# Two mixture-of-experts layers: the picks' weights and sums moved from gathers on the token side to accumulating scatters on the expert side

**Profile.** How to read it: one execution, slowest core, us unless ns; L and a number is a source line. 1 busy time by engine, 2 the same in 40 slices (tenths; PEclk the granted TensorE clock), 3 DMA queues, 4 the chain that set the end, 5 groups by cost and what they waited for, 6 DMA issues and landing times. The chain is left out here.

```text
span 2076.1 us, 38819 instructions
## 1 busy us (share of the span) xinstructions
PE 1464.4 (71%) x13394; PEld 1239.7 (60%) x13394; DVE 1088.6 (52%) x3452; ACT 590.4 (28%) x1444; POOL 598.5 (29%) x743
## 2 busy tenths in 40 slices
PE   0599786992979983662875556999941599898831
PEld 0599564772768882442764434777741588888720
DVE  8960444337323332552369954777257565565534
ACT  0000332110033331010477633666230033333300
POOL 6430000002333334870620021110110733333256
PEclk9999997995589997676998868999755599999965
DMA  0000001000089994442226685454010189999933
GB/s 27 1 1 1 16 0 34 23 16 3 1 267 319 321 308 131 103 116 74 62 98 255 271 295 153 155 175 129 1 42 9 69 289 322 313 327 308 304 110 110
DMA packets 147184, 288.43 MB, mean 139 GB/s; under 512 B 33144, under 2 KB 114484, under 8 KB 145012
## 3 DMA queue, kind: packets, MB, share of 16 engines
q1 hardware_dynamic: 122356, 250.82, 35.8%
q0 software_dynamic: 24704, 35.93, 6.2%
HBM read 216.17 MB, written 70.35 MB: 138 GB/s over the span
## 5 line engine op out<-in xcount | busy, mean ns | idle before, releaser
L1199 PE MATMUL ex_pg<-ex_xT,ex_w 128*128 128x128 f32 x1280 | 179.5, 284 | 48.0 <-DMA ex_w<-in_m_w 35.0
L1199 PEld LDWEIGHTS ex_pg<-ex_xT,ex_w 128*128 128x128 f32 x1280 | 158.4, 195 | 66.6 <-ACT ex_xT L1233 30.4
L1170 POOL DMA_INDIRECT ex_xg<-moe_rows,ex_idx x160 | 155.8, 974 | 127.4 <-POOL ex_idx L1167 126.7
L1741 PE MATMUL bi_ps<-bi_pos,bi_spread 64*32 64x128 f32 x4128 | 139.1, 290 | 65.1 <-ACT bi_spread L1751 49.8
L334 PE MATMUL s_ps<-s_x,s_q 64*64 64x32 f32 x1024 | 129.9, 311 | 73.0 <-DVEq L286 73.0
L334 PEld LDWEIGHTS s_ps<-s_x,s_q 64*64 64x64 f32 x1024 | 129.7, 222 | 73.0 <-DVEq L286 73.0
L1199 PE MATMUL ex_pl<-ex_xT,ex_w 128*128 128x128 f32 x1280 | 171.6, 278 | 0.0
L1741 PEld LDWEIGHTS bi_ps<-bi_pos,bi_spread 64*32 64x32 f32 x4128 | 120.1, 115 | 84.0 <-ACT bi_spread L1751 59.9
L1208 PE MATMUL ex_py<-ex_w,ex_mid 128*128 128x256 f32 x640 | 165.0, 380 | 1.0 <-DVE ex_mid L1297 0.6
L1199 PEld LDWEIGHTS ex_pl<-ex_xT,ex_w 128*128 128x128 f32 x1280 | 158.3, 195 | 0.0
L2170 ACT ACTIVATE a_pr<-a_sc,a_nm 128x257 f32<-128x257 f32 x256 | 115.6, 500 | 100.9 <-DVE a_nm L2126 100.6
(11 more groups left out here) (347 smaller groups left out, 2848.1 us busy)
## 6 DMA issues: line engine op xcount, KB each, us to landing
ex_w<-in_m_w SPq DMA_DIRECT2D x160, 771.0 KB, 5.9
a_bt<-attn_bias SPq DMA_DIRECT2D x64, 516.0 KB, 5.9
attn_bias<-bi_T SPq DMA_DIRECT2D x14, 2322.0 KB, 7.9
moe_y<-ex_y SPq DMA_DIRECT2D x160, 128.0 KB, 5.5
ex_xg<-moe_rows,ex_idx POOLq DMA_INDIRECT x160
attn_v<-pj_v SPq DMA_DIRECT2D x8, 274.1 KB
a_v<-attn_v SPq DMA_DIRECT2D x8, 272.0 KB, 7.2
moe_rows<-mi_tn SPq DMA_DIRECT2D x17, 128.0 KB, 1.7
```

The lines of the kernel that those rows point to most:

```text
L1170: nc.gpsimd.indirect_dma_start(xg[r][:], None, m.rows.rearrange("t p d -> (t p) d"), bass.IndirectOffsetOnAxis(idx[r][:], 0)).then_inc(x_i ...
L1199: last = nc.tensor.matmul(banks[q][:, 0, f * P:(f + 1) * P], up(r, c, f0 + f), xT[q][:, c], start=c == 0, stop=c == KC - 1)
L1741: last = nc.tensor.matmul(ps[s % 4][g * MB:(g + 1) * MB, i // 3, (i % 3) * NBK:(i % 3 + 1) * NBK], spread[s % 2][rw, c, i], pos[rw, table, ...
```

**Starting point.**

- median of 3 runs: 2078.4 us
- the profiled execution, its own time: 2077.95 us
- its span in the profile: 2076.1 us
- granted TensorE clock, mean: 0.848 of full
- busy: PE, DVE, POOL, ACT: 71%, 52%, 29%, 28%
- moved by DMA: 288.43 MB

**Reference program.**

```
h[t] = h[t] + sum over picks of  w[t, e] * (W2[e] @ act(W1[e] @ norm(h)[t] + b1[e]) + b2[e])
```

**Modification.**

**Tables.** The layer's DRAM table of token rows gets 128 spare rows at its end (`m.table`). `m.y` goes; two new DRAM tables `m.sums[0]` and `m.sums[1]` have a row for each token and spare rows (2304 rows of 1 KB each in both layers). In the routing phase POOL sets a tile `zero` of 128 x 4608 to zero, and SP stores it over both tables and 128 rows of it over the spare rows.

**Routing.** The weights are computed ahead of the wait for the ranks, and `ratio`, each pick's weight divided by its token's number plus one. `hot_t` gets a second half: ACT writes `ratio` times the first half, one instruction per pick and token tile (72 and 68). The product gives 2M columns: the token's number plus one, and the pick's weight. DVE turns them into `idcols` (empty slots get a spare row, each partition its own) and `wcols` once the products are done, and `comb`'s readers wait behind that. `gslot` goes.

**Experts.** ACT's eviction multiplies each row by its weight. The store on SP goes. POOL's loop is written out: the copy of the indices goes, and seven tiles behind the gather it issues an indirect DMA that adds the tile's 128 rows to the rows of their tokens in DRAM, even tiles in one table, odd ones in the other. It waits for the eviction, and for the landing of the tile two before it, since tiles of the same table may hold the same token. At the end POOL waits for all.

**Collecting.** The gathers go. The first layer's collecting loads, for each image, its 258 rows of either table (two plain DMAs of 258 KB, issued by POOL, 86 partitions); the second's loads them for two token tiles (two of 256 KB, issued by SP, three groups deep). DVE adds them in two instructions per image or group.

```diff
@@ routing_phase
+            G.memset(zero[:], 0.0).then_inc(zeroed, 1)
+            sp.wait_ge(zeroed, 1)
+            for q in range(2):
+                sp.dma_start(m.sums[q].rearrange("(p n) d -> p (n d)", p=P), zero[:]).then_inc(cleared, 16)
+            sp.dma_start(m.table[NT * TS:], zero[:, 0:D]).then_inc(cleared, 16)
+            sp.wait_ge(cleared, 16 * 3)
...
+            dve.wait_ge(ids_ps, 1)
+            V.tensor_copy(wcols[:], pid[:, 0, M:2 * M])
+            own(V.tensor_scalar(lost[:], pid[:, 0, 0:M], 0.0, spare[:], ALU.is_equal, ALU.mult))
+            own(V.scalar_tensor_tensor(idcols[:], pid[:, 0, 0:M], -1.0, lost[:], ALU.add, ALU.add))
...
-            act.wait_ge(ids_ps, 1)
-            nc.scalar.activation(idcols[:], pid[:, 0, 0:M], ACT.Copy).then_inc(ids_ready, 1)
+            for t in range(NT):
+                act.wait_ge(hot_odd if t % 2 else hot_even, t // 2 + 1)
+                for k in range(K):
+                    last = nc.scalar.activation(hot_t[:, t, k, 1], hot_t[:, t, k, 0], ACT.Copy, scale=ratio[:, t, k:k + 1])
+                last.then_inc(hot_w, 1)
...
-                    last = nc.tensor.matmul(pid[:, 0, 0:M], hot_p[:, t, k], hot_t[:, t, k],
+                    last = nc.tensor.matmul(pid[:, 0, 0:2 * M], hot_p[:, t, k], hot_t[:, t, k].rearrange("p z m -> p (z m)"),
@@ experts_phase
-            def store(i, r):
-                t = R * i + r
-                sp.wait_ge(y_ready, t + 1)
-                sp.dma_start(m.y[bass.ds(t * ETILE, ETILE)], y[r][:]).then_inc(y_out[r], 16)
...
+            LAG = 7
+            def gather(t):
                 free(pool, xt_ps, t - 3)
-                nc.gpsimd.tensor_copy(idx[r][:], idcols[:, bass.ds(t, 1)]).then_inc(idx_ready, 1)
...
+                nc.gpsimd.indirect_dma_start(xg[t % R][:], None, m.table,
+                                             bass.IndirectOffsetOnAxis(idcols[:, t:t + 1], 0)).then_inc(x_in[t % R], 16)
+            def scatter(t):
+                pool.wait_ge(y_ready, t + 1)
+                if t >= 2:
+                    pool.wait_ge(y_out[(t - 2) % R], 16 * ((t - 2) // R + 1))
+                nc.gpsimd.indirect_dma_start(m.sums[t % 2], bass.IndirectOffsetOnAxis(idcols[:, t:t + 1], 0), y[t % R][:], None,
+                                             compute_op=ALU.add).then_inc(y_out[t % R], 16)
+            for t in range(M + LAG):
+                if t < M:
+                    gather(t)
+                if t >= LAG:
+                    scatter(t - LAG)
...
-                A_(y[r][:], py[q][:, 0, 0:D], ACT.Copy).then_inc(y_ready, 1)
+                A_(y[r][:], py[q][:, 0, 0:D], ACT.Copy, scale=wcols[:, t:t + 1]).then_inc(y_ready, 1)
@@ Combine (first layer)
+        for b in range(B):
+            if b >= 2:
+                pool.wait_ge(self.added, b - 1)
+            for z in range(2):
+                self.nc.gpsimd.dma_start(self.yg[b % 2][:, z], self.m.sums[z][b * SP:(b + 1) * SP].rearrange(
+                    "(u p) d -> p u d", p=TS)).then_inc(self.y_in[b % 2], 16)
...
+        own(self.nc.vector.tensor_tensor(rows, rows, self.yg[q][:, 0], ALU.add))
+        self.nc.vector.tensor_tensor(rows, rows, self.yg[q][:, 1], ALU.add).then_inc(self.added, 1)
@@ output_phase (second layer), SP
+            for g in range(R):
+                load(g)
+            for g in range(B + 1):
+                sp.wait_ge(added, g + 1)
...
+                if g + R <= B:
+                    load(g + R)
```

More of the change, by code:

```diff
@@ L624, in __init__ @@
         self.A = {k[3:]: v for k, v in A.items() if k.startswith(f"m{n}_")}
-        self.rows = nc.dram_tensor(f"moe{n}_rows", (self.NT, self.TS, D), F32).ap()
-        self.y = nc.dram_tensor(f"moe{n}_y", (self.M * ETILE, D), F32).ap()
+        self.NR = -(-(self.NT * self.TS + ETILE) // P) * P
+        self.table = nc.dram_tensor(f"moe{n}_rows", (self.NT * self.TS + ETILE, D), F32).ap()
+        self.rows = self.table[0:self.NT * self.TS].rearrange("(t p) d -> t p d", p=self.TS)
+        self.sums = [nc.dram_tensor(f"moe{n}_sum{q}", (self.NR, D), F32).ap() for q in range(2)]
 def moe0_input_phase(nc, h, ident, m, lg):
@@ L992, in _ @@
             dve.sem_inc(mask_ready, 1)
+            V.tensor_tensor(ex[:], top[:], top[:, :, 0:1].to_broadcast([TS, NT, K]), ALU.subtract)
+            V.tensor_tensor(work[:], lg[:], per_expert(top[:, :, 0]), ALU.subtract).then_inc(lg_shift, 1)
+            dve.wait_ge(ex_ready, 1)
+            if m.first:
+                own(V.tensor_reduce(ssum[:, 0], work[:], AX.X, ALU.add))
+                own(V.reciprocal(ssum[:, 0], ssum[:, 0]))
+                own(V.tensor_tensor(ex[:], ex[:], ssum[:, 0].unsqueeze(2).to_broadcast([TS, NT, K]), ALU.mult))
+                own(V.tensor_reduce(ssum[:, 1], ex[:], AX.X, ALU.add))
+                own(V.tensor_scalar(ssum[:, 1], ssum[:, 1], 1e-20, None, ALU.add))
+            else:
+                own(V.tensor_reduce(ssum[:, 1], ex[:], AX.X, ALU.add))
+            own(V.reciprocal(ssum[:, 1], ssum[:, 1]))
+            own(V.tensor_tensor(wts[:], ex[:], ssum[:, 1].unsqueeze(2).to_broadcast([TS, NT, K]), ALU.mult))
+            own(V.reciprocal(ratio[:], tok[:].unsqueeze(2).to_broadcast([TS, NT, K])))
+            own(V.tensor_tensor(ratio[:], ratio[:], wts[:], ALU.mult))
             dve.wait_ge(rank_ps, 1)
@@ L1111, in experts_phase @@
         w = [sb(f"w{r}", [P, WC]) for r in range(R)]
-        idx = [sb(f"idx{r}", [ETILE, 1], U32) for r in range(R)]
         xg = [sb(f"xg{r}", [ETILE, D]) for r in range(R)]
@@ L1261, in _ @@
             four_tiles(0, first=True)
-            with act.Fori(1, NI - 1) as i:
+            for i in range(1, NI - 1):
                 four_tiles(i)
@@ L1327, in add @@
-    def add(self, dve, own, b, q, h):
-        for u in range(IT):
-            t, r = b * IT + u, q * IT + u
-            dve.wait_ge(self.y_in[r], (b - q) * (8 * self.K) + 16 * self.K)
-            for k in range(self.K):
-                ins = self.nc.vector.scalar_tensor_tensor(h[:, t, :], self.yg[r][:, k], self.wts[:, t, k:k + 1], h[:, t, :],
-                                                          ALU.mult, ALU.add)
-                if k < self.K - 1:
-                    own(ins)
-                else:
-                    ins.then_inc(self.added, 1)
@@ L1341, in output_phase, with __init__, loads @@
-def output_phase(nc, h, ident, m, wts, gslot, comb, out):
-    R, T, K = 6, m.NT, m.K
+    OWN = 1
+    def __init__(self, nc, ph, m):
+        self.nc, self.m = nc, m
+        self.yg = [ph.sb(f"yg{q}", [TS, 2, IT, D]) for q in range(2)]
+        self.y_in = [ph.sem(f"y_in{q}") for q in range(2)]
+        self.added = ph.sem("added")
+    def loads(self, pool):
+        for b in range(B):
[4 more added lines that the diff above has]
+                    "(u p) d -> p u d", p=TS)).then_inc(self.y_in[b % 2], 16)
@@ L1344, in output_phase @@
+    def add(self, dve, own, b, q, h):
+        rows = h[:, bass.ds(b * IT, IT), :] if not isinstance(b, int) else h[:, b * IT:b * IT + IT, :]
+        dve.wait_ge(self.y_in[q], (b - q) * 16 + 32)
+        own(self.nc.vector.tensor_tensor(rows, rows, self.yg[q][:, 0], ALU.add))
+        self.nc.vector.tensor_tensor(rows, rows, self.yg[q][:, 1], ALU.add).then_inc(self.added, 1)
+def output_phase(nc, h, ident, m, comb, out):
+    R, T = 3, m.NT
     with Phase(nc, "out") as ph:
-        yg = [ph.sb(f"yg{r}", [RT, K, D]) for r in range(R)]
+        yg = [ph.sb(f"yg{r}", [RT, 2, UT, D]) for r in range(R)]
@@ L1548, in _ @@
                 nc.gpsimd.memset(v[q][:], 1.0).then_inc(v_ones, 1)
-            comb.gathers(pool)
+            comb.loads(pool)
         @block.vector
@@ L1579, in step @@
                 last.then_inc(v_ready, 1)
-            pairs(own.loop(B // 2 - 2, 2 * (norm.OWN + comb.OWN * (m.K - 1)), first=1), step)
+            pairs(own.loop(B // 2 - 2, 2 * (norm.OWN + comb.OWN), first=1), step)
         @block.scalar
```

157 lines of the change are left out of this document (52 added, 105 removed).

**After the run.** New time over old: 0.990, so faster.

The changed kernel takes **2057.58 us** (median of 9 runs, 2050.84 to 2060.66) against 2078.4 (median of 9, 2067.01 to 2084.31): a ratio of **0.990**, 95% interval 0.988 to 0.9924. The forecast was 2055 us, so the time came out 2.6 us beside it, inside the range and on the likelier side. Its terms did less well: two of them were off by 18 us each, in opposite directions, so the closeness of the total is luck. The experiments are about the terms. The profiled execution of the changed kernel took 2050.84 us, with a span of 2049.0; it is the fastest of its nine, 6.7 us under their median, and stands 27.1 us under the profiled execution before.

The account below looks back on a forecast made before the run. The prediction took the DMA engines to bound the experts' stages and POOL's gathers both collecting stages. Its terms, -62 - 35 + 64 + 1 + 9 = -23 us, gave 2055 us against 2078.4, range 1985 to 2150.

Parts of the forecast that it names:

- the first collecting: First layer's collecting stage: gathers go, the two-engine stores then allow an image every 13.6 us; -35 us.
- the second collecting: Second layer's collecting stage: gathers replaced by SP's loads, eight groups at 2.6 us, 31 us in place of 92.9; -62 us.
- the experts: Both experts' stages: the accumulating scatter lengthens the period from 3.28 to 3.68 us, +64 us, with +1 of small terms.
- After, I estimate 5 us for the loads: Start of the first layer's collecting: loads take 5 us, so the first attn_q is issued at about 822, 22 us earlier.
- seven periods gain 2.2 us each: First layer's collecting: the period per image falls from 15.8 to 13.6 us, 15 us gained over seven.
- at the same 95.7%: Experts' stages: with the DMA engines' share unchanged, 3.52 us of work per tile gives a period of 3.68 us.
- +1.5 us, twice: End of each experts' stage: POOL must issue the last scatter and it must land, against SP's store; +1.5 us each.
- Routing: Both layers' routing stages: wider products and small instructions cost +9 us (+4 to +18); the zeroing costs nothing.
- some 25 run at the lower level: Second layer's routing: of 80 instructions left, some 25 run at the lower clock, 0.1 us more each; +5 with the rest.
- The cheap add: Rival, experts' stages: a scatter costs the engines the store's 0.39 us, the period stays 3.28 us; 1991 us, chance 0.2.
- The tables' order: Rival, experts' stages: scatters waiting for landings two tiles back set a period of 4.35 us; 2162 us, chance 0.2.
- The loads on two engines: Rival, first layer's collecting: POOL's 86-partition loads share the stores' two engines, 25 us per image; 2126 us, chance 0.1.

**Why the prediction was right, and where it was not.**

**Right in its mechanism, and in its total by luck.** The three large terms have the sign of the forecast, though the first collecting gave only half of its own, and the bounds named were the ones found: the DMA engines in the experts' stages, DVE in the second collecting, the two-engine stores in the first. The six stages sum to -31 us where -23 was forecast. That the time still came out 2.6 us beside the forecast is luck: the first collecting gained 18 us less than forecast and the experts cost 18 less.

**The second collecting, -66 for -62.** The term was mis-sized by the group: 2.06 us, three additions back to back, where I put 2.6 with waits and the loads' bandwidth. The 5 us for the first pair were right (5.0), and the end, with the short group and the store, took 3.5 us where I put 5.

**The first collecting, -17 for -35.** The pace after the change was right (13.2 for 13.6). Two steps failed. The first is "After, I estimate 5 us for the loads": they take 14.9. I never counted POOL's time for issuing four of them (7.5 us), nor how they land; with the loads on SP, and split, the 5 us hold. From the first add to the first `attn_q` it is 19.2 us, not 16 (850.19 - 830.99). So the start gained 8.9 us, not 22. The second is "seven periods gain 2.2 us each": the first six gained 2.6 each, but the last period before was 5.9 us (938.94 to 944.82), since no gathers were left, and the last one after was 13.4, so from the first `attn_q` to the last `attn_v` the gain is 8.1 us (107.6 to 99.4), not 15. The drain stayed as it was (13.3 and 13.4), and the 2 us taken off for it were not due.

**The experts, +47 for +65**, by errors that partly cancel. The engines' work of a tile, 3.52 us, came out to the digit in the stretch that I had used, but by luck: the add cost 0.88 to 0.95 us and not the 0.77 of "the add must fetch the 128 rows from DRAM as a gather does (0.38) and write them as the store did (0.39)", and the other two queue shares came out 0.11 to 0.18 us smaller together than I had them. The sentence "at the same 95.7%" failed: the engines went to 98.5%, which took 0.11 us off the period. Over whole layers the period rose by 0.136 and 0.241 us, 31 us in all, half of the +64. There the work rose by 0.33 and 0.31 us, to 3.45 and 3.47, and the engines' share from 94.5% to 100% (590 to 780 us) and from 95.9% to 98.2% (1670 to 1975 before, 1675 to 2000 after). So the step that failed is that the pauses in the engines' work would stay. They shrank, and took up a fifth of the added work in the second layer and over half in the first. Against that stands the end: "+1.5 us, twice" was 22 us. I counted one issue and one landing. There are three scatters behind the last eviction, 5.1 us; a landing of 3.7 us; and 4.0 to 6.5 us in which POOL ends its part of the stage, which no row of before showed because it was covered. The start was better than -2: -5.5 us; why it is so much more than the index copy was not tried.

**POOL's issue.** I took the scatter's issue at a gather's 1 us; it is 1.6. It did not count, with 3.2 under 3.57, but the margin was 0.4 us and not 1.1. The eviction's scale was not free either, 475 ns for 383, which cost nothing on an engine that waited. The evictions' wait, "10 us cover it", was wrong too: it was 115 us in 200. It was harmless, as eight buffers show.

**Routing, +5.5 for +9**, and the zeroing hidden as said. In the second layer the first step on DVE comes 0.7 us later, behind one more load, and the end takes 1.3 us more. That leaves 2.3 us for the rest, the wider products in it, for which I put +5. The step that failed is "some 25 run at the lower level": in 64 of the last instructions the granted clock was 1.00 after (1643.13 to 1654.01) and 0.65 before (1633.57 to 1644.81), so 192 columns took 0.170 us and 96 had taken 0.176. It had been at 0.91 from 1624 to 1643 us already, with PE busy for 12.9 of 19 us. I had let the clock rise when it rose before.

**The rivals.** The cheap add (0.2): a write of scattered rows is as cheap as the store, but the add is not; half true. The tables' order (0.2): real with one table, at half its pace with two and so under the engines', by 0.4 us. The loads on two engines (0.1): not so.

**What to carry to other kernels.**

An add to rows in DRAM cost the DMA engines 2.5 times a write here, beside other loads. It pays where it takes gathers off a stage bound by their issue, not where those engines are full already; its gain here is that of the collecting stages. When a bound is removed, price the next one before anything else, and ask whether it can be removed too: splitting 86 partitions into 80 and 6 was worth 10 us under the old bound (2078.8 to 2068.5) and 48 under the new one. A total that comes out right says little of its terms. And a queue's work that moves to the end of a stage brings its backlog, its landing and the engine's own ending with it.

**What the runs showed of the hardware that I had not expected.**

- An accumulating indirect DMA moves 131 KB in 144 packets, about one for each of its 128 rows; a plain scatter of the same rows takes 48; POOL's issue takes 1.60 us against 0.99.
- Alone, an add takes 1.14 us of all 16 engines and lands in 3.7 us (a plain scatter takes 0.32 us of them); beside the weight loads it lands in 6.3.
- POOL takes 4.0 and 6.5 us from its last instruction of an experts' stage to the next stage. What it does there stays open: no DMA queue moves anything from 2016 to 2022 us, and whether it hangs on the loops that are now written out, POOL's and ACT's, was not tried.
- The two plain loads of an image cost POOL 1.83 us of issue each, more than a gather of 128 single rows.
- A wait of over half the time on an engine (ACT, 115 of 200 us) can cost nothing.
